# Weight conversions over quarters of the columns, and transposes in two iterations instead of three

### Which function is being tuned?

```python
# attention, on xn = layernorm(x); 32 query heads of 64, 8 key/value heads
q, k, v = xn @ Wq.T, xn @ Wk.T, xn @ Wv.T
a_dot = softmax(q_h @ k_h.T / 8) @ v_h
a_mem = elu(q) @ memory / (elu(q) @ memory_norm)
x = x + a_dot * (1 - w) + a_mem * w                     # w = sigmoid(memory_weight)
# feed-forward, on y = layernorm(x)
top2 = renormalised top 2 of softmax(y @ router_w.T)
moe  = sum over the 2 experts e: c_e * (silu(y @ gate_w[e]) * (y @ up_w[e])) @ down_w[e]   # width 1408
shared = (silu(y @ s_gate_w + b) * (y @ s_up_w + b)) @ s_down_w + b                        # width 2816
x = x + moe + shared
```

### Which lines change?

Each conversion's source and destination, a block of 128 rows by 5632 columns, is viewed as 4 quarters of 1408 columns, quarter first, then row. The bytes moved are the same, in the same number of DMAs. The eight transposes of a half of a row tile in the second normalisation are issued four in iteration 13 and four in iteration 14, in place of two, three and three in iterations 12 to 14; the wait for the normalised rows and for psJ moves from 12 to 13 with them.

```diff
@@ pool_prog, convert
                 if v >= 0:
                     g.wait_ge(s_cv[v % 4], 16 * (v // 4 + 1))
-                g.dma_start(ew_b[P * u:P * (u + 1), :], ew_d[P * u:P * (u + 1), :]).then_inc(s_cv[u % 4], 16)
+
+                g.dma_start(ew_b[P * u:P * (u + 1), :].rearrange("p (a w) -> a p w", a=4),
+                            ew_d[P * u:P * (u + 1), :].rearrange("p (a w) -> a p w", a=4)
+                            ).then_inc(s_cv[u % 4], 16)
@@ tensor_prog, the attention loop
-                elif b >= 1 and 1 <= n <= 8 and 12 <= tc < 15:
+                elif b >= 1 and 1 <= n <= 8 and 13 <= tc < 15:
                     T, h = 4 * (b - 1) + (n - 1) // 2, (n - 1) % 2
-                    if tc == 12:
+                    if tc == 13:
                         t.wait_ge(s_ln, NT + T + 1)
                         t.wait_ge(s_jev, JP[("tr", T, h)])
-                    ins = transposes(NT + T, h, psJ, (0, 2, 5)[tc - 12], (2, 5, 8)[tc - 12])
+                    ins = transposes(NT + T, h, psJ, 4 * (tc - 13), 4 * (tc - 12))
                     if tc == 14:
                         ins.then_inc(s_j, 1)
```

### What did one profiled run look like?

One profiled execution on the slowest core, in us unless ns is written; L12 is line 12 of the kernel. 1 busy time (PEld: TensorE's weight loads), 2 busy tenths in 40 slices (PEclk: granted clock), 3 DMA queues, 4 the chain that ended last, 5 costly groups with the idle time before them and its releaser, 6 DMA issues.

```text
span 3450.4 us, 65768 instructions; the slowest of 8 cores (3430.3 to 3450.4 us)
## 1 busy us (share of the span) xinstructions
PE 3245.7 (94%) x24978; PEld 1727.4 (50%) x25259; DVE 931.1 (27%) x2146; ACT 1252.6 (36%) x1528; POOL 674.3 (20%) x732
## 2 busy tenths in 40 slices
PE   4989999899988888998999999989999999999998
PEld 2434444444444444444444444456666666666664
DVE  4423334435434433210111122211111111111111
ACT  2348899999989992010000000001111101111110
POOL 0000000000000000011100000044444444444443
PEclk9999999999999999999999999999999999999999
DMA  8976788887888855899999665445586483773823
GB/s 197 171 135 136 151 156 155 160 157 149 158 150 138 134 98 137 125 116 131 122 123 123 126 193 145 138 176 165 148 251 180 121 256 84 229 213 94 254 48 60
DMA packets 130717, 517.91 MB, mean 150 GB/s; under 512 B 64624, under 2 KB 65136, under 8 KB 96880
## 3 DMA queue, kind: packets, MB, share of 16 engines
q0 software_dynamic: 92544, 386.18, 58.2%
q1 hardware_dynamic: 37872, 127.52, 12.6%
HBM read 1152.52 MB, written 230.24 MB: 401 GB/s over the span
## 4 chain that ended last, share of the span: by engine, by line
PE 84%; DMA 6%; ACT 5%; issue 3%; DVE 1%; another core or an unknown queue 0%; ACTq 0%; SPq 0%; POOLq 0%; DVEq 0%; POOL 0%
PE psS L914 22%; PE psS L814 16%; PE psV L894 10%; PE psS L704 8%; PE psV L721 8%; PE psV L858 8%; PE psQ L685 5%; ACT pb L1006 4%; DMA wqr<-wq_b 2%; PE psJ L738 1%; DMA xb<-x 1%; DMA sgu_sb<-sgu 1%; PE psS L637 1%; PE psS L646 1%; DVE stat L1077 1%
## 5 line engine op out<-in xcount | busy, mean ns | idle before, releaser
L1006 ACT ACTIVATE pb<-psS 128x1024 bf16<-128x1024 f32 x1024 | 984.1, 1033 | 70.0 <-PE psS L704 60.5
L814 PE MATMUL psS<-xlnT,sgu_sb 128*128 128x512 bf16 x2757 | 612.9, 382 | 23.1 <-DMA sgu_sb<-sgu 16.8
L1038 ACT ACTIVATE sl<-psS 128x352 bf16<-128x352 f32 x156 | 72.5, 465 | 1111.7 <-PE psS L914 1106.2
L704 PE MATMUL psS<-qT,kT 64*128 64x512 bf16 x2048 | 405.2, 388 | 56.1 <-ACT pb L1006 24.9
L814 PEld LDWEIGHTS psS<-xlnT,sgu_sb 128*128 128x128 bf16 x2816 | 276.7, 98 | 357.0 <-issue 31.3
L721 PE MATMUL psV<-va,pb 128*128 128x65 bf16 x8192 | 435.1, 195 | 14.6 <-issue 12.5
L721 PEld LDWEIGHTS psV<-va,pb 128*128 128x128 bf16 x8192 | 313.9, 98 | 253.1 <-issue 243.2
L914 PE MATMUL psS<-wc,xgT 128*128 128x352 bf16 x1872 | 380.4, 314 | 5.5 <-DMA wc<-ew_b,widx 3.7
L914 PE MATMUL psS<-wd,xgT 128*128 128x352 bf16 x2496 | 380.5, 313 | 2.1 <-DVE hr L1405 2.1
L545 POOL DMA_INDIRECT wd<-ew_b,widx x273 | 272.8, 999 | 331.8 <-PE psS L914 221.1
L914 PEld LDWEIGHTS psS<-wd,xgT 128*128 128x128 bf16 x2496 | 243.1, 98 | 127.6 <-issue 2.4
(11 more groups left out here) (146 smaller groups left out, 2467.5 us busy)
## 6 DMA issues: line engine op xcount, KB each, us to landing
ew_b<-ew POOLq DMA_DIRECT2D x96, 1408.0 KB, 16.4
xb<-x SPq DMA_DIRECT2D x32, 1024.0 KB, 14.4
wqr<-wq_b SPq DMA_DIRECT2D x64, 512.0 KB, 5.7
sgu_sb<-sgu POOLq DMA_DIRECT2D x22, 1024.0 KB, 17.1
x_r<-xb SPq DMA_DIRECT2D x16, 1024.0 KB, 10.8
x2s<-x_r SPq DMA_DIRECT2D x64, 256.0 KB, 4.2
out<-osb SPq DMA_DIRECT2D x64, 256.0 KB, 3.8
sdn<-sdn POOLq DMA_DIRECT2D x4, 2816.0 KB, 21.0
```

Source lines behind the costliest of these rows:

```text
L704: ins = t.matmul(psS[:, o:o + 512], kT[64 * hd:64 * hd + 64, S * (n % 4) + P * tc:S * (n % 4) + P * (tc + 1)], qT[64 * hd:64 * hd + 64, 51 ...
L814: ins = t.matmul(ps, sgu[:, o:o + P], xln((tb + 1) % 4, kc, 0, 512), start=(kc == 0), stop=(kc == KC - 1))
L1006: own.mark(s.activation(pb[:, 1024 * (it % 3):1024 * (it % 3 + 1)], psS[:, 1024 * (it % 2):1024 * (it % 2 + 1)], AF.Exp, scale=SCALE), s_ex)
L1038: own.mark(s.activation(sl[:, CG * (n % 2):CG * (n % 2 + 1)], psS[:, 512 * (n % 2):512 * (n % 2) + CG], AF.Silu), s_dsil)
```

### How fast was the old version?

| | before |
|---|---|
| time, three runs, us | 3457.6, 3479.77, 3665.09 (median 3479.77) |
| profiled execution: time, us | 3452.75 |
| profiled execution: span of the slowest core, us | 3450.4 |
| spans of the eight cores, us | 3430.3 to 3450.4 |
| TensorE busy | 3245.7 us, 94% |
| ScalarE busy | 1252.6 us, 36% |
| granted TensorE clock, eight cores | 0.987 to 0.990 |
| conversions: number, output each, median to landing | 96, 1408 KB, 16.4 us |
| packets, all queues | 130717 |

### Faster or slower?

New time over old: 1.320, so slower.

The changed kernel took 4,577.75 us (median of 4 runs, 4,576.82 to 4,581.49), 1.320 times the kernel before (95% interval 1.3126 to 1.3272): slower by about 1,110 us. The prediction had 3,457 us and a range up to 3,525 us. (All cores of one die are at times at a lower clock, whatever the kernel; every comparison here uses executions, or in one trace a core, that this did not touch.)

A forecast was written before the change was run, and what follows sets the result against it. The prediction took ScalarE's exponentials to set attention's pace. From some 3,465 us it summed -15 (issue stalls) + 5 (shared expert's loads) + 2 (transposes) = -8 us, giving about 3,457 us, range 3,415 to 3,525 us.

The forecast's parts named there:

- I estimate 1 us more for one, still inside the period: Attention: with more packets, one conversion lands 1 us later than the 14.9 us median, within 17.1 us per head pair.
- the 5 us that the prediction gave to later loads of the shared expert's weights: Shared expert: slower conversions delay its weight loads, so perhaps 5 us reach TensorE; those waits were 16.8 us before.
- four times as many: Conversions: packets a quarter as long, hence four times the number, counted against the gain.
- The 18 KB that the prediction worked out: Software DMA queue in attention: packet size before the change, from 80.02 MB / 4,448.
- The way to the other side: Conversions 20% longer, 17.9 us, overrun 17.1 us; shared expert's weights late, about 3,550 us; 13% for over 2% slower.
- The gain, 15 us from shorter issue stalls: Attention, TensorE: instruction fetch queues behind long conversion packets; shorter ones give back perhaps half of 32 us, 15 us.
- The transposes, 2 us at most: Attention: moving transposes, four in an iteration instead of three, adds no work and costs 2 us at most.

### Why was the prediction wrong?

**The main cause.** The changed conversions have a dimension of 4 outermost, the quarters, and only 4 of the core's 16 DMA engines carried each one: it moved at a flat 54 GB/s, against 105 GB/s with a dimension of 8 outermost, and in the middle of a conversion each packet started 0.211 us after the fourth one before it. Alone it then takes 30 to 32 us (35.3 us in attention's traffic, 14.9 us before), longer than the 16 to 17 us of a pair of heads. Only one is under way at a time, so 35 of attention's 64 were still to be issued when attention ended, and the loads of the shared expert's weights stand behind them in the same in-order queue: TensorE idled 1,145 us in one piece. With the same pieces of 1,408 columns but the row outermost, each conversion as two DMAs side by side, the kernel took 3,475.2 us instead of 4,577.75 us. With the quarters outermost and four conversions under way in place of one, it took 3,540.2 us.

**The step that failed: "I estimate 1 us more for one, still inside the period", said of a conversion.** It measured 20 us more in attention, 35.3 us against 14.9 us, and so twice the period. With it failed the 5 us that the prediction gave to later loads of the shared expert's weights: TensorE waited 1,188.6 us for them, against 16.8 us before. The estimate rests on the number of packets alone and says nothing of the engines over which they are spread, nor of the order of dimensions in the diff, `a p w` and not `p a w`. The runs showed that packet length costs little: 2,048 packets of 704 B on 16 engines landed in 16.9 us in attention, 2 us more than 64 of 22 KB, while 512 packets on 4 engines took 35.3 us. The packets were also not "four times as many" but eight times: one had held two rows, 22 KB. (The 18 KB that the prediction worked out is a mean over a conversion's 64 such packets and 16 small ones.)

**The way to the other side was the right one, at less than a tenth of its size (93 us above the forecast, against 1,120).** The prediction said that a conversion that outlasts its period of 17.1 us pushes the loads of the shared expert's weights back and makes TensorE wait; that is what happened. It priced this with a landing 20% longer, 17.9 us, an overrun of 0.8 us in each of 64 periods, 51 us in all, and some 100 us of queue in the shared expert; how these make its 3,550 us it did not work out. With the measured landing, the same sum is 64 x 35.3 = 2,260 us against about 1,050 us of attention, 1,200 us late: near the 1,145 us. The mechanism was there; the term that was mis-sized is the landing. In the kernel before, 15 of the 55 conversions issued in 300 to 1240 us already waited for the one ahead of them, so there was almost no slack to lose.

**The gain, 15 us from shorter issue stalls.** TensorE's stalls for nothing that the profile shows, in 300 to 1240 us of attention, went from 32 us to 0.2 us, and attention took 43 us less from first to last exponential (1,038 against 1,081 us), so something of this was real. But the reason given, shorter packets, does not carry it alone. In this window, with the share of the 16 engines that the software and the hardware DMA queue took together:

| kernel | longest packets of conversions | both DMA queues, share of 16 engines | stalls, us |
|---|---|---|---|
| before | 22 KB | 80.9% | 32 |
| transposes alone | 22 KB | 83.0% | 40 |
| quarters outermost, four under way | 2,816 B | 93.7% | 31 |
| row outermost, the pieces of the change | 2,816 B | 84.8% | 16 |
| 16 pieces | 704 B | 89.9% | 7 |
| 8 pieces | 1,408 B | 59.4% | 0 |
| the change | 2,816 B | 40.9% | 0.2 |

With packets of 2,816 B the stalls were 0.2, 16 and 31 us, rising with the share of the engines that was busy; at 80 to 90% busy they were fewer with shorter packets. Both seem to count, in single traces; that it is instruction fetch that waits was argued and not shown.

**The transposes, 2 us at most.** Alone, they gave 3,469.6 us against 3,465.2 to 3,497.8 us before: no difference that can be measured, and none as small as 2 us could be.

**The rest of the 5 us for the shared expert.** Its gate and up took 34.7 us longer even after the gap. TensorE's waits for its weights other than the long one were 1188.6 - 1144.7 = 43.9 us in four pieces, against 16.8 us before, which is 27 of the 35 us: the loads run among conversions there too.

### What carries over to other kernels?

Read the outermost dimension of a DMA's access pattern before its packets: if it has fewer than 16 members, most DMA engines may idle. The signs here were a flat rate and a low DMA share while a transfer was waited for: 54 GB/s and 27.2% of 16 engines with a dimension of 4, and 105 GB/s in the middle of a conversion with one of 8. The Trainium skill, "DMA: Bandwidth & Descriptors", section "Rules for kernel authors", advises putting a dimension whose size is a multiple of 16 outermost, best the 128 rows; with the row or 16 pieces outermost the gap between attention and the shared expert fell here from 1,146 to 34 and 101 us.

Where transfers go one at a time through an in-order queue, ask by how much each may grow before it outlasts its period: in the kernel before 15 of 55 were already at that limit, and everything behind them, loads of other stages too, pays the sum and not the difference of one. A wait that names one transfer may have been made by what stood ahead of it: compare the wait (1,144.7 us) with the time of that transfer itself (35 us).

### What was unexpected in the hardware?

Engines without a share of the data seem to go through as many packets of under 512 B as the others have with data: the counts of such packets are 12 x 128, 8 x 128 and none for a conversion with 4, 8 and 16 pieces outermost. That they run on the engines without data is a reading of these counts; the profile names no engine. Conversions under way together with 4 engines each used different ones: with up to four under way in place of one, the queue's share of the 16 rose from 22.5% to 71.6%, and one started every 17.1 us, where the same four engines would need 27 us for each. And with 4 and with 8 engines carrying data, each gave 13 GB/s of converted output both with packets of 2,816 B (54 GB/s in all) and of 1,408 B (105 GB/s).
